# A graph network on one core: layer 1's table made and stored in four parts, normalised nodes and boundary one-hots made during the gather pass

### Which function is being tuned?

```python
h = jnp.maximum(_layernorm(x, axis=-1), 0.0)
x = x + _L0_gnn_ref(h, Wq, Wk, Wv, Wscale, src, dst)      # attention, then a product with Wscale
h = jnp.maximum(_layernorm(x, axis=-1), 0.0)
x = x + _L1_gnn_ref(h, edge_index, edge_weight, W1_w, W1_b)
...
def _L1_gnn_ref(x, ...):
    deg_inv = jnp.where(deg > 0, 1.0 / jnp.sqrt(deg), 0.0)
    norm = deg_inv[from_] * deg_inv[to_]
    m_j = norm[:, None] * (x_j + x_j * x_i @ W1_w.T + W1_b)
    out = jax.ops.segment_sum(m_j, to_, num_segments=n)
```

### Which lines change?

The node tiles are cut into four parts of 16, 16, 12 and 5. As soon as a part's batches have their statistics, the variance, the root, the scale and the shift of that part alone are worked out; VectorE also makes `rstd*dinv` and `shift*dinv`, and ScalarE writes the table straight from X as Relu(scale*X + bias), one tile after another, between the copies of later batches. `dinv` is worked out ahead of the batches. Normalised nodes H (49 tiles) and the boundary one-hots (48, in two ScalarE operations each) are made by ScalarE inside layer 1's gather pass, one tile of each in 16 edge tiles. ScalarE's part of all three gather passes is unrolled 16 times instead of 8.

```diff
-PARTS = [(a, min(a + 13, NODE_TILES)) for a in range(0, NODE_TILES, 13)]
-H_PARTS = 2
+PART_ENDS = (3, 7, 10, BATCHES - 1)
+PARTS = [(a * TILES, min(b * TILES + TILES, NODE_TILES)) for a, b in zip((0, 4, 8, 11), PART_ENDS)]
+T_LAG = 3
+T_BURST = 6
...
-            def norm_stats(done):
+            def norm_stats(done, a=0, b=NODE_TILES):
...
-            v.wait_ge(d0["xadd"], NODE_TILES)
-            tile_batches(v, [(1, node_add(p0, None)), (0, batch_stats(p0)), (0, extra_batch)])
-            norm_stats(p0["stats"])
-            norm_scale(1)
             v.wait_ge(act_step, 2)
             link(v.reciprocal(dtmp[:, 1, :], dtmp[:, 0, :]))
             link(v.scalar_tensor_tensor(dinv[:], deg, 0.0, dtmp[:, 1, :], ALU.is_gt, ALU.mult), "dinv")
-            first = PARTS[H_PARTS][0]
-            def h1(s, k, r):
-                at = bass.ds(s + first, 1)
-                v.tensor_scalar(H[:, at, :], X[:, at, :], rstd[:, at], shift[:, at], ALU.mult, ALU.add).then_inc(s_h1v, 1)
             link(v.tensor_copy(Tst[:, :, F], dinv[:]))
-            staged(v, NODE_TILES - first, RING, [(0, h1)])
-            v.wait_ge(s_h1v, NODE_TILES - first)
-            link(v.tensor_scalar(H[:, first:, :], H[:, first:, :], 0.0, None, ALU.max))
-            for a, b in PARTS[H_PARTS:] + PARTS[:H_PARTS]:
-                if b <= first:
-                    v.wait_ge(s_h1, b)
-                v.tensor_tensor(Tst[:, a:b, 0:F], H[:, a:b, :], dinv[:, a:b].unsqueeze(2).to_broadcast([P, b - a, F]),
-                                ALU.mult).then_inc(s_t1, 1)
+            def part_scale(n):
+                a, b = PARTS[n]
+                v.wait_ge(act_step, ROOTS[1] + n)
+                link(v.reciprocal(rstd[:, a:b], ln[:, 3, a:b]))
+                link(v.scalar_tensor_tensor(shift[:, a:b], ln[:, 0, a:b], -0.5, rstd[:, a:b], ALU.mult, ALU.mult))
+                v.tensor_tensor(t_scale[:, 0, a:b], rstd[:, a:b], dinv[:, a:b], ALU.mult)
+                link(v.tensor_tensor(t_scale[:, 1, a:b], shift[:, a:b], dinv[:, a:b], ALU.mult), f"part{n}")
+            v.wait_ge(d0["xadd"], NODE_TILES)
+            add_x, stats_x = node_add(p0, None), batch_stats(p0)
+            for b in range(BATCHES + 1):
+                if b < BATCHES:
+                    add_x(b, b % 2, b // 2, min(TILES, NODE_TILES - b * TILES))
+                if b - 2 in PART_ENDS:
+                    part_scale(PART_ENDS.index(b - 2))
+                if b:
+                    stats_x(b - 1, (b - 1) % 2, (b - 1) // 2, min(TILES, NODE_TILES - (b - 1) * TILES))
+                if b - 1 in PART_ENDS:
+                    norm_stats(p0["stats"], *PARTS[PART_ENDS.index(b - 1)])
+            part_scale(len(PARTS) - 1)
...
-            def pass_rows(q, kind, width):
-                staged(a, EDGE_TILES, RING, [(0, keep(q, keep_g, width, q["kept"])), (RING, index(q, kind))],
-                       {0: keep_slots})
+            def pass_rows(q, kind, width, more=None):
+                staged(a, EDGE_TILES, 2 * RING, [(0, keep(q, keep_g, width, q["kept"])), (RING, index(q, kind))]
+                       + [(0, more)] * bool(more), {0: keep_slots}, group=RING)
...
-            tile_batches(a, [(0, turned_copy(p0))])
-            root(1)
-            a.wait_ge(dve_step, mark["ln1"])
-            staged(a, PARTS[H_PARTS][0], RING, [(0, lambda s, k, r: a.activation(
-                H[:, bass.ds(s, 1), :], X[:, bass.ds(s, 1), :], ACT.Relu,
-                bias=shift[:, bass.ds(s, 1)], scale=rstd[:, bass.ds(s, 1)]).then_inc(s_h1, 1))])
-            pass_rows(g1, 1, F + 1)
+            def part_root(n):
+                lo, hi = PARTS[n]
+                a.wait_ge(dve_step, mark[f"var{1 + n}"])
+                a.activation(ln[:, 3, lo:hi], ln[:, 3, lo:hi], ACT.Sqrt).then_inc(act_step, 1)
+            def t_tile(s):
+                a.wait_ge(dve_step, mark[f"part{...}"])
+                a.activation(Tst[:, s, 0:F], X[:, s, :], ACT.Relu, bias=t_scale[:, 1, s:s + 1],
+                             scale=t_scale[:, 0, s:s + 1]).then_inc(s_t1, 1)
+            turn, made, ready = turned_copy(p0), 0, 0
+            for b in range(BATCHES):
+                turn(b, b % 2, b // 2, min(TILES, NODE_TILES - b * TILES))
+                if b - T_LAG in PART_ENDS:
+                    n = PART_ENDS.index(b - T_LAG)
+                    part_root(n)
+                    ready = PARTS[n][1]
+                for s in range(made, min(made + T_BURST, ready)):
+                    t_tile(s)
+                made = max(made, min(made + T_BURST, ready))
+            for n, (lo, hi) in enumerate(PARTS):
+                if hi > ready:
+                    part_root(n)
+                for s in range(max(made, lo), hi):
+                    t_tile(s)
+            def h_tile(s):
+                a.activation(H[:, bass.ds(s, 1), :], X[:, bass.ds(s, 1), :], ACT.Relu, bias=shift[:, bass.ds(s, 1)],
+                             scale=rstd[:, bass.ds(s, 1)]).then_inc(s_h1, 1)
+            def extra_far(s):
+                a.activation(onehot_x[:, bass.ds(s, 1), :], iota_row[:].unsqueeze(1), ACT.Abs, scale=-1.0,
+                             bias=col[:, 0, bass.ds(s + EDGE_TILES, 1)]).then_inc(s_extra_far, 1)
+            def extra_near(s):
+                a.wait_ge(s_extra_far, s + 1)
+                a.sem_inc(s_extra_seen, 1)
+                at = onehot_x[:, bass.ds(s, 1), :]
+                a.activation(at, at, ACT.Relu, scale=-1.0, bias=ones[:, 0:1]).then_inc(s_extra_hot, 1)
+            def beside(s, k, r, *_):
+                if k == 0:
+                    h_tile(r)
+                elif k in (5, 10) and not (isinstance(r, int) and r >= EXTRA):
+                    (extra_far if k == 5 else extra_near)(r)
+            pass_rows(g1, 1, F + 1, beside)
...
-            for n, (a, b) in enumerate(PARTS[H_PARTS:] + PARTS[:H_PARTS]):
-                sp.wait_ge(s_t1, n + 1)
+            for a, b in PARTS:
+                sp.wait_ge(s_t1, b)
                 sp.dma_start(t1[:, a:b, :], Tst[:, a:b, :]).then_inc(s_t1d, 16)
```

More of the change, by code:

```diff
@@ L118, in staged @@
         with eng.Fori(1, rounds) as r:
-            values = {lead: f(r * unroll + lead, unroll) for lead, f in setups.items()}
+            values = {lead: f(r * unroll + lead, min(group, unroll)) for lead, f in setups.items()}
             for j in range(unroll):
+                if j and j % group == 0:
+                    values = {lead: f(r * unroll + (j + lead), group) for lead, f in setups.items()}
                 for lead, body in stages:
                     body(r * unroll + (j + lead), (j + lead) % unroll, r + (j + lead) // unroll,
-                         *([values[lead][j]] if lead in setups else []))
+                         *([values[lead][j % group]] if lead in setups else []))
         peeled(rounds * unroll, count)
@@ L219, in graph_layers @@
         rstd = sb("rstd", [P, NODE_TILES])
+        t_scale = sb("t_scale", [P, 2, NODE_TILES])
         shift = sb("shift", [P, NODE_TILES])
@@ L327, in graph_layers @@
         act_step = sem("act_step")
-        ROOTS = (1, 3, 4, 5)
+        ROOTS = (1, 3, 7, 8)
         pe_prep = sem("pe_prep")
@@ L336, in graph_layers @@
         s_h1 = sem("s_h1")
-        s_h1v = sem("s_h1v")
         s_t1d = sem("s_t1d")
@@ L344, in graph_layers @@
         s_extra_hot = sem("s_extra_hot")
+        s_extra_far = sem("s_extra_far")
+        s_extra_seen = sem("s_extra_seen")
         att = dict(rows=sems("att_rows", 4), near=sems("att_near", HROWS), hotT=sem("att_hotT"), kexp=sem("att_kexp"),
@@ L474, in _ @@
             link(v.tensor_copy(wsT[:], ps[6][:, 0:F]), "weights")
-            def norm_stats(done):
[L478 to L485, removed]
+            def norm_stats(done, a=0, b=NODE_TILES):
+                me, qe, mo, qo = (stats[:, a:b, j] for j in (1, 2, 4, 5))
+                v.wait_ge(done, b)
+                link(v.tensor_tensor(ln[:, 0, a:b], me, mo, ALU.add))
+                link(v.tensor_tensor(ln[:, 1, a:b], me, mo, ALU.subtract))
+                link(v.tensor_tensor(ln[:, 2, a:b], qe, qo, ALU.add))
+                link(v.tensor_tensor(ln[:, 1, a:b], ln[:, 1, a:b], ln[:, 1, a:b], ALU.mult))
+                link(v.tensor_scalar(ln[:, 2, a:b], ln[:, 2, a:b], 1.0 / F, EPS, ALU.mult, ALU.add))
+                link(v.scalar_tensor_tensor(ln[:, 3, a:b], ln[:, 1, a:b], 0.25, ln[:, 2, a:b], ALU.mult, ALU.add),
                      f"var{len([m for m in mark if m.startswith('var')])}")
@@ L949, in root @@
             def root(n):
-                a.wait_ge(dve_step, mark[f"var{n}"])
+                a.wait_ge(dve_step, mark[f"var{n if n == 0 else n + len(PARTS) - 1}"])
                 a.activation(ln[:, 3, :], ln[:, 3, :], ACT.Sqrt).then_inc(act_step, 1)
@@ L976, in body @@
                 def body(s, k, r):
+                    k, r = k % RING, 2 * r + k // RING
                     slot_free(a, q["rows"][k], r)
@@ new lines, in t_tile @@
+            def t_tile(s):
```

(3 more changed lines are left out.)

### What does the profiler show before the change?

How to read it: one execution, slowest core, us unless ns; L and a number is a source line. 1 busy time by engine, 2 the same in 40 slices (tenths; PEclk the granted TensorE clock), 3 DMA queues, 4 the chain that set the end, 5 groups by cost and what they waited for, 6 DMA issues and landing times.

```text
span 4608.4 us, 85448 instructions
## 1 busy us (share of the span) xinstructions
PE 2934.2 (64%) x9778; PEld 2044.5 (44%) x9778; DVE 2392.3 (52%) x7854; ACT 1654.4 (36%) x6707; POOL 3176.7 (69%) x3352
## 2 busy tenths in 40 slices
PE   5566666666636666666677666666667666666666
PEld 4455656565524433333354343344334343443334
DVE  5577777777654444444465444444446444444444
ACT  3244444444423333333365333333333333333332
POOL 3777777777447777777733777777772677777775
PEclk9677676777655555555587555555558655555555
DMA  4544444444132222222224222222224322222222
GB/s 135 133 129 130 129 128 129 130 128 128 51 65 53 53 53 53 53 53 53 52 84 163 53 52 52 52 53 53 52 52 163 104 52 53 53 53 52 52 52 67
DMA packets 199269, 369.33 MB, mean 80 GB/s; under 512 B 63441, under 2 KB 119449, under 8 KB 199146
## 3 DMA queue, kind: packets, MB, share of 16 engines
q0 software_dynamic: 115776, 265.60, 22.8%
q1 hardware_dynamic: 83370, 102.37, 7.3%
HBM read 301.24 MB, written 66.49 MB: 80 GB/s over the span
## 4 chain that ended last, share of the span: by engine, by line
PE 31%; DMA 29%; issue 15%; POOL 11%; DVE 11%; DVEq 2%; POOLq 1%; SPq 1%; ACT 0%; ACTq 0%
DMA span<-t_d,idx 26%; PE ps L1311 22%; POOL span L900 8%; DVE SUMS L679 4%; DMA span<-qv_d,idx 2%; PE ps L1337 2%; POOL rows L900 2%; PE ps L1338 2%; PE ps L1252 1%; DVE SUMS L629 1%; DVEq L679 1%; PE ps L1210 1%; PE ps L1276 1%; POOL span L888 1%; DVE work L636 1%
## 5 line engine op out<-in xcount | busy, mean ns | idle before, releaser
L888 POOL DMA_INDIRECT span<-t_d,idx x2352 | 2223.2, 945 | 870.8 <-PE ps L1311 659.5
L1311 PE MATMUL ps<-span,onehot 128*128 128x128 f32 (+1 forms) x4704 | 1852.3, 497 | 1155.7 <-DVE SUMS L679 612.1
L1311 PEld LDWEIGHTS ps<-span,onehot 128*128 128x128 f32 x4704 | 1177.0, 311 | 1832.0 <-DVE SUMS L679 1015.6
L994 ACT ACTIVATE rows<-span 128x128 f32 (+1 forms) x2352 | 730.0, 310 | 2039.1 <-DMA span<-t_d,idx 2038.7
L679 DVE TENSOR_TENSOR SUMS<-SUMS,ps 128x128 f32 (+1 forms) x2352 | 679.4, 289 | 1393.6 <-PE ps L1311 1389.3
L505 DVE TENSOR_SCALAR onehot<-iota_row,col 128x128 f32<-128x128 f32 x2352 | 734.4, 313 | 335.8 <-PE ps L1311 332.1
L900 POOL DMA_INDIRECT span<-qv_d,idx x672 | 666.3, 992 | 209.4 <-issue 193.6
L1210 PE MATMUL ps<-big,work 128*128 x1664 | 340.1, 368 | 263.6 <-DVE work L549 262.6
L978 ACT ACTIVATE idx<-col 128x1 int32 (+1 forms) x2352 | 436.9, 187 | 0.1
L1210 PEld LDWEIGHTS ps<-big,work 128*128 128x128 f32 x1664 | 289.9, 262 | 314.4 <-issue 314.4
L1003 ACT ACTIVATE onehot<-iota_row,near 128x128 f32<-128x128 f32 x832 | 287.1, 393 | 302.5 <-PE ps L1252 294.2
(11 more groups left out here) (199 smaller groups left out, 1696.9 us busy)
## 6 DMA issues: line engine op xcount, KB each, us to landing
t_d<-rows SPq DMA_DIRECT2D x98, 512.0 KB, 2.6
span<-t_d,idx POOLq DMA_INDIRECT x2352, 2.5
work<-near_d SPq DMA_DIRECT2D x208, 128.0 KB, 3.1
span<-qv_d,idx POOLq DMA_INDIRECT x672, 2.9
qv_d<-rows SPq DMA_DIRECT2D x49, 128.0 KB, 1.7
rows<-qv_d,idx POOLq DMA_INDIRECT x160, 2.9
t_d<-rows SPq DMA_DIRECT2D x3, 838.5 KB, 15.1
rows<-key_d SPq DMA_DIRECT2D x104, 16.2 KB
```

The source lines that it names most:

```text
L888: g.indirect_dma_start(ring[:, k, 0:width], None, table, bass.IndirectOffsetOnAxis(ap=idx[:, k:k + 1], axis=0)).then_inc(q["rows"][k], 16)
L994: a.activation(where[:, bass.ds(at, 1), 0:width], ring[:, k, 0:width].rearrange("p (a f) -> p a f", a=1), ACT.Copy).then_inc(done, 1)
L1311: t.matmul(ps[k][:, 0:width], onehot[:, k, :], ring[:, k, 0:width], start=True, stop=True).then_inc(g["summed"], 1)
```

### How fast was the old version?

| | us |
|---|---|
| median of three runs | 4607.17 |
| the profiled execution's own time | 4610.19 |
| its span | 4608.4 |
| last sum of layer 0 ends | 1242.4 |
| statistics of all tiles done, ln line L480 starts | 1278.5 |
| first store of the table issued | 1297.3 |
| last store landed (chain of waits) | 1320.2 |
| first gather of layer 1 | 1321.0 |
| last gather of layer 1 starts | 2299.9 |

### What was expected?

The prediction took ScalarE as the new limit of the stage before layer 1's first gather, and GpSimd as pacing the pass. First gather 25 us earlier, pass 1 us longer: 4607 - 25 + 1 = 4583 us, range 4573 to 4595.

### Did it help?

The kernel needs nearly the same time, 0.39% less.

The kernel after the change takes 4586.36 us (median of 6 runs, 4582.1 to 4592.96) against 4604.85 us before (median of 6 runs); the ratio is 0.9961, with a 95% interval of 0.9949 to 0.9973. The prediction was 4583 us, range 4573 to 4595.

What follows compares the result with a forecast made beforehand.

Steps and rivals of the forecast that it cites:

- the gather waits for the stores alone, and that overlapping them is the gain: Stage before layer 1's first gather: stores hold the gather 23.7 us more; overlapping them helps bring it 25 us earlier.
- 7 us of store time remain behind the last tile: End of the stage: last store issued near 1288 us, 7 us allowed to landing, first gather near 1296.
- VectorE paced the batches and taking the one-hots away would help: Batches before the table: VectorE sets their pace, 0.67 + 0.85 + 0.85 us each; the change takes the one-hots out.
- part 0 can't start before the copy of batch 6, at 1259.2 us: Start of the table tiles: not before that copy, at 1259.2 us at the old pace, little earlier in the new order.
- ScalarE is the new limit, with 25 us of work and 4 us of waits: Table making: 19 + 7 x 0.6 + 1.5 = 25 us of ScalarE work, some 4 us waiting between ScalarE and VectorE.
- ScalarE's added work hides in the gather pass: Layer 1's gather pass: about 1 us more in 16 tiles (20 us) hides behind GpSimd's 1.25 us per edge tile.
- The forecast way to a slower kernel: Gather pass: added ScalarE work makes GpSimd miss its slot, 1 us per 16 tiles, 49 us, giving 4631; slower 0.05.
- a gain of 24 us from 4607: Whole kernel: 25 us off the stage and 1 us added, 4607 - 25 + 1 = 4583 us.
- the 1 us allowed for the pass: Gather pass: the moved ScalarE work should hide, perhaps costing 1 us in all.

### Why was the prediction right, and which of its terms were mis-sized?

**The main cause.** The kernel became 18.5 us faster (4604.85 to 4586.36) mainly because most of the table's 3.2 MB is stored while later parts are still being made: parts 0 and 1, 32 of 49 tiles, have been sent off before the third part's tiles are begun. Before, the DMA engines were idle for 54.9 us after layer 0 and then busy for some 24 us, of which 17.9 lay behind the last table tile; after, 7.8 us lie between the last table tile and the first gather instead of 18.8. These 11.0 us, and 8.0 us by which the last tile comes sooner, are the 19.0 us that the stage lost. With the same new kernel, but its stores held until the last tile, the stage grew by 15.6 us, and the kernel took 4603.67 us against 4608.31 for the old one beside it, a ratio whose interval (0.9983 to 1.0002) holds 1. That is more than 11.0 us because it also takes away the 5.0 us by which the old kernel's first store went out before its last tile. The page "Perfetto Trace Analysis" of the Trainium skill, section DMA Optimizations, says that where DMA engines are idle, splitting transfers so that some start sooner may end the task sooner. Both kernels had four stores; what the 15.6 us show is the sooner start.

**That the gather waits for the stores alone, and that overlapping them is the gain:** right as far as the larger part of the gain goes, as above.

**That 7 us of store time remain behind the last tile:** right, 6.9 us in the chain of waits.

**That VectorE paced the batches and taking the one-hots away would help:** right in direction. It was not given a number of its own. With them put back the stage grew by 4.5 us, less than the 10.2 us that twelve groups of 0.85 us cost VectorE, since after the first part's root VectorE waits for others (2.82, 1.39 and 2.83 us for products in the trace of the kernel after).

**That part 0 can't start before the copy of batch 6, at 1259.2 us in the trace before:** the time came out near, by luck. The row at 1259.21 us is the copy of batch 7; that of batch 6 is this one:

```profile
1257.08 0.60 ACT L1063 ACTIVATE span<-ps 128x512 f32<-128x512 f32 x1 [1.97 <-PE ps L1285]
```

After the change the copy of batch 6 started 13.2 us after layer 0's last sum, and ScalarE then waited 3.57 us for the first part's variance on VectorE, so that the root came at 17.4 us. The misread row had given 16.8.

**That ScalarE is the new limit, with 25 us of work and 4 us of waits:** here is the step that missed. The work was nearly right: ScalarE is busy 22.8 us between the first root and the last tile. The waits were mis-sized: it stood idle for 11.7 us of that stretch instead of about 4, and the chain of waits runs through it for only 11.0 of the 34.6 us. So the last tile came 51.9 us after layer 0's last sum where 45.6 had been reckoned, and the stage shrank by 19 us where 25 had been forecast. The largest single piece is a collision that the prediction did not look at: GpSimd clears SUMS for 5.54 us as soon as its own part of the batches is done, and one VectorE operation on 16 numbers per partition, in the middle of the second part's variance, took 4.70 us instead of 0.18. With the clearing put off until the last scale was known the stage was 4.2 us shorter, and ScalarE waited 6.5 us instead of 11.7. The trace of the kernel before already showed the pair (the copy of dinv, 5.63 us at the moment of the clearing; 0.21 us with the clearing moved, and a stage 5.1 us shorter). The change had freed that copy from the clearing and put the variance under it; the two nearly cancel.

The other 2 of the 6 us are read from the trace and not tested by a run. Two things stand on the chain of waits. ScalarE works through its queue in the order of the program, as the trace shows it: the copy of batch 7 stood behind the first part's root, which waited for VectorE, and six tiles, and TensorE idled for 5.88 us; the last part's root stood behind the third part's twelve tiles, and VectorE idled for 2.64 us. And when TensorE went on after those 5.88 us its granted clock was 0.50 and no longer 1.00: three groups of eight products on the chain took 2.0 to 2.1 us each and not 1.06, a group of four 1.06 and not 0.60. From these rows the lower clock put up to 3.5 us into the chain, an estimate. How much of it the stage would give back is open; in the kernel with its stores held, where the clock rose one group sooner, the stretch from the first root to the second part's variance was 0.9 us shorter. In what share order and clock make up the remainder is open.

**That ScalarE's added work hides in the gather pass:** right. ScalarE went from 258 to 299 us busy of 800, GpSimd kept its 1.25 us per edge tile, and the pass took 977.6 us against 978.9. The forecast way to a slower kernel, 1 us in each group of 16 edge tiles, did not happen at all.

**That the time came within 3.4 us of the forecast** is in part chance. Forecast was a gain of 24 us from 4607, measured is one of 18.5 us; the kernel before took 4604.85 us over six runs where the sum had started from 4607, and the 1 us allowed for the pass was not needed.

### What carries over to other kernels?

Where a stage ends in a store that another engine waits for, look for the stretch in which the DMA engines are idle and cut the producer so that most bytes leave inside it; the last piece should be the small one (no run here varied its size). When work is moved between engines that pass batches round, count what stands in front of what in each queue, not only the busy time, and look whether TensorE is left idle and goes on at the lower clock. And when an operation is many times longer than its like elsewhere, look at what GpSimd does in that moment: a clearing that nobody waits for yet can be moved to a stretch in which VectorE has nothing urgent to do.

### What did the runs show of the hardware?

GpSimd's clearing of SUMS holds up some VectorE operations and not others. Beside it a copy took 5.63 us instead of 0.21, a tensor-scalar operation on 16 columns 4.70 instead of 0.18, four one-hots 4.81 instead of 0.86, and with the clearing moved the first two were back at 0.21 and 0.17; tensor-tensor operations on SBUF took 0.18 to 0.19 us under the same clearing, and beside it an addition from PSUM and four statistics kept their 0.67 and 0.86 us (in the kernel with the one-hots put back). While GpSimd divides the sums, on the other hand, which reads SBUF, a tensor-tensor operation with two inputs in SBUF took 1.00 us instead of 0.19 (seen in the traces, with no run that moves it):

```profile
1262.60 0.19 DVE L487 TENSOR_TENSOR ln<-stats 128x16 f32<-128x16 f32 x1
1262.74 1.05 POOL L915 TENSOR_TENSOR onehot<-SUMS,rden 128x512 f32 x1 [0.21 <-issue]
1262.83 1.00 DVE L488 TENSOR_TENSOR ln<-stats 128x16 f32<-128x16 f32 x1
```

The page "SBUF — State Buffer" of the Trainium skill, section Who interferes with whom, states this: the two engines share one pair of SBUF ports as an exclusive lock, copies and tensor-scalar operations may take both pairs, and an operation with two SBUF inputs contends with a GpSimd instruction that reads SBUF, not with one that only writes it. Both patterns measured here agree with that rule.

TensorE's granted clock had two levels in the stage. It was 1.00 (2.4 GHz) over the 7 us before 1263, in which TensorE was busy throughout, and 0.50 (1.2 GHz) at 1269.59, when it went on after 5.88 us without work: eight 128x128 products took 1.06 us at the one level and 2.08 at the other. It was back at 1.00 for the products from 1276 on, and again 0.50 at 1286.24, after 8.47 us without work. In the kernel before, where TensorE was busy for 15.3 of the 21 us from 1251 to 1272, it stayed at 1.00.
